# Row transfers for four tiles instead of two, relu z on VectorE, and loads for two supers at a time in a graph network's message pass

**Profile.** How to read it: one execution, slowest core, us unless ns; L and a number is a source line. 1 busy time by engine, 2 the same in 40 slices (tenths; PEclk the granted TensorE clock), 3 DMA queues, 4 the chain that set the end, 5 groups by cost and what they waited for, 6 DMA issues and landing times.

```text
span 4076.2 us, 80154 instructions
## 1 busy us (share of the span) xinstructions
PE 3225.1 (79%) x18852; PEld 2716.0 (67%) x18852; DVE 1805.6 (44%) x3397; ACT 1282.1 (31%) x1874; POOL 3033.8 (74%) x3237
## 2 busy tenths in 40 slices
PE   6788888178888878788787888877788777778787
PEld 5452222078887777777777777877777777777776
DVE  3769999233343333333333333333333333333335
ACT  0638998122222222222222222222222222222224
POOL 7777777777777777777777777777777777777774
PEclk9999999988888787787877877778877888887876
DMA  7855555334344344343433434444343444443432
GB/s 219 301 152 145 143 142 143 110 92 99 88 104 100 88 97 99 89 97 90 96 95 93 97 93 97 97 94 97 93 96 90 96 96 94 97 93 96 96 92 63
DMA packets 296579, 444.10 MB, mean 109 GB/s; under 512 B 139682, under 2 KB 149212, under 8 KB 291844
## 3 DMA queue, kind: packets, MB, share of 16 engines
q1 hardware_dynamic: 181805, 250.37, 20.9%
q0 software_dynamic: 101664, 156.36, 19.7%
q10 hardware_dynamic: 12652, 32.64, 3.1%
HBM read 379.74 MB, written 59.30 MB: 108 GB/s over the span
## 4 chain that ended last, share of the span: by engine, by line
POOL 61%; issue 23%; PE 6%; SPq 4%; DMA 2%; DVE 1%; ACTq 1%; ACT 1%; DVEq 0%; POOLq 0%
POOL G L606 61%; PE ps L922 2%; SPq L361 1%; PE ps L933 1%; DMA G<-tabA,idx_all 1%; ACTq L361 1%; PE ps L842 1%; DMA eaS<-pieces 1%; SPq L399 1%; DVE Hpre L1172 1%; PE ps L906 1%; PE ps L1000 0%; SPq L356 0%; PE ps L925 0%; PE ps L924 0%
## 5 line engine op out<-in xcount | busy, mean ns | idle before, releaser
L606 POOL DMA_INDIRECT G<-tabA,idx_all x3113 | 2937.2, 944 | 970.0 <-issue 964.8
L922 PEld LDWEIGHTS ps<-w3p,rO 97*128 97x128 f32 x6448 | 1233.0, 231 | 73.3 <-issue 21.7
L922 PE MATMUL ps<-w3p,rO 97*128 97x96 f32 x6448 | 1264.5, 334 | 0.0
L933 PE MATMUL ps<-HXb 128*97 128x137 f32 x6448 | 1116.3, 341 | 181.1 <-DVE gacc L1199 160.2
L933 PEld LDWEIGHTS ps<-HXb 128*97 128x97 f32 x6448 | 1029.9, 210 | 204.6 <-DVE gacc L1199 181.4
L1172 DVE TENSOR_TENSOR Hpre<-ps,G 128x768 f32<-128x768 f32 x303 | 290.2, 958 | 1424.5 <-DMA G<-tabA,idx_all 1162.8
L735 ACT ACTIVATE rO<-ps 96x1024 f32<-96x1024 f32 x404 | 411.2, 1018 | 1167.0 <-issue 851.2
L742 ACT ACTIVATE HXb<-Hpre 128x768 f32<-128x768 f32 x403 | 341.1, 846 | 1312.1 <-DVE Hpre L1172 1083.9
L925 PE MATMUL ps<-Bw,rO 120*128 120x96 bf16 x3224 | 743.5, 231 | 0.0
L906 PE MATMUL ps<-eaS,weS 96*96 96x512 bf16 x808 | 291.1, 447 | 501.1 <-DMA eaS<-pieces 300.2
L1159 DVE TENSOR_TENSOR rO<-dlB,ps 120x1024 bf16<-120x1024 bf16 x404 | 491.0, 1215 | 155.9 <-DMA dlB<-dloc_rows 155.7
(11 more groups left out here) (134 smaller groups left out, 1076.4 us busy)
## 6 DMA issues: line engine op xcount, KB each, us to landing
dlB<-dloc_rows SPq DMA_DIRECT2D x404, 240.0 KB
G<-tabA,idx_all POOLq DMA_INDIRECT x3113
GX<-tabA ACTq DMA_DIRECT2D x2560, 0.4 KB
GX<-tabA SPq DMA_DIRECT2D x2560, 0.4 KB
spill<-G SPq DMA_DIRECT2D x80, 384.0 KB, 3.6
Gs<-spill SPq DMA_DIRECT2D x80, 384.0 KB
room<-pieces ACTq DMA_DIRECT2D x101, 288.0 KB
eaS<-pieces SPq DMA_DIRECT2D x404, 72.0 KB
```

Source lines behind the costliest of these rows:

```text
L606: pool.indirect_dma_start(G[:, s % RS, t * C:(t + 1) * C], None, table, bass.IndirectOffsetOnAxis(ap=idx_all[:, s * TS + t:s * TS + t + 1] ...
L922: pe.matmul(o, rE[:, b, t * P:(t + 1) * P], w3p[:, :], start=True, stop=False)
L933: last = pe.matmul(ps[0:C1, 6 + b, 0:HX], HXb[:, b, t, 0:C1], HXb[:, b, t, :], start=(t == 0), stop=(t == TS - 1))
```

**Old kernel.**

| | before |
|---|---|
| time, median of 3 | 4084.68 us (4078.05 to 4085.52) |
| profiled execution | 4078.59 us, span 4076.2 us |
| TensorE matmul busy | 3225.1 us (79%) |
| VectorE busy | 1805.6 us (44%) |
| ScalarE busy | 1282.1 us (31%) |
| GpSimd busy | 3033.8 us (74%) |
| gathers from tabA by GpSimd | 3113 |
| row transfers | 2560 by SyncE, 2560 by ScalarE |
| chain that ended last | GpSimd 61%, issue 23%, TensorE 6%, SyncE's queue 4% |

**Task.**

```python
def mlp(h, W, b, gamma, beta):
    h = relu(h @ W + b)
    mu, var = mean(h, axis=0), mean(square(h - mean(h, axis=0)), axis=0)
    return gamma * (h - mu) * rsqrt(var + 1e-5) + beta

node_feat = mlp(x, W_node, ...)
edge_feat = mlp(edge_attr, W_edge, ...)
message = mlp(concatenate([x[src], x[dst], edge_feat], axis=1), W_msg, ...)
agg = segment_sum(message, dst, num_segments=12500)
out = layernorm(x + agg + node_feat)
```

**Change tried.**

- Four tiles (FT = 4) of the last super of each turn come by row transfers, 512 rows a turn: SyncE has 58 partitions (232 rows, 16 in most steps, from step 2 on), ScalarE 70 (280 rows, from step 0 on). GpSimd gathers the other four tiles.
- relu z moves from ScalarE to VectorE, behind the one-hot oht and ahead of hpre.
- eaS and dlB get four buffers, and one DMA loads two supers; in each step SyncE issues its loads ahead of its row transfers. The offsets into tabB are loaded into registers four at a time.
- The spilled supers are steps 2, 3, 12 and 13; Gs has two buffers, loaded by one DMA.
- To make room, rw, sumR and sumQ lie in parts of other buffers; two engines wait once for stores of tabA before they write there.

```diff
-SPILLED = (1, 6, 11, 16)
+SPILLED = (2, 3, 12, 13)
-FT = 2
-ROW_SPLIT = (0, 64, P)
-FROM = (3, 0)
-ROWS = ((8, 8, 8, 8, 8, 8, 8, 8, 8, 8, 8, 8, 8, 8, 8, 8),
-        (8, 8, 8, 8, 8, 8, 8, 8, 8, 8, 8, 8, 8, 8, 8, 8))
+FT = 4
+ROW_SPLIT = (0, 58, P)
+FROM = (2, 0)
+ROWS = ((16, 16, 16, 8, 16, 16, 8, 16, 16, 16, 8, 16, 16, 8, 16, 16, 8),
+        (16, 16, 16, 16, 16, 16, 16, 16, 12, 16, 16, 16, 16, 16, 16, 16, 16, 12))
-        Gs = sb("Gs", [P, TS * C])
+        Gs = sb("Gs", [P, 2, TS * C])
-        eaS = sb("eaS", [KZ, 2, SE], BF16)
-        dlB = sb("dlB", [KB, 2, SE], BF16)
+        eaS = sb("eaS", [KZ, 4, SE], BF16)
+        dlB = sb("dlB", [KB, 4, SE], BF16)
...
+        def pair_at(i, m):
+            return (4 + m) // 2 % 2, PER // 4 * i + (4 + m) // 4 + 1, (4 + m) % 4
...
-            def load_ea(s, b):
-                sp.dma_start(eaS[0:KS, b, 0:SE], attrs(s * SE, SE)).then_inc(ea_in[b], 16)
+            def load_ea(s, at, n=2):
+                half, _, slot = at
+                sp.dma_start(eaS[0:KS, slot:slot + n, :].rearrange("r b n -> r (b n)"), attrs(s * SE, n * SE))\
+                    .then_inc(ea_in[half], 16)
...
+            def load_pair(i, u, n):
+                sp.wait_ge(z_done, n - 2)
+                load_ea(super_at(i, u), pair_at(i, u))
+                sp.wait_ge(oht_done, n - 2)
+                load_dl(super_at(i, u), pair_at(i, u))
...
             def load_spilled(s):
-                sp.dma_start(Gs[:, :], spill[bass.ds(s, 1), :, :].rearrange("o p n -> (o p) n")).then_inc(gs_in, 16)
+                sp.dma_start(Gs[:, :, :], spill[bass.ds(s, 2), :, :].rearrange("s p n -> p s n")).then_inc(gs_in, 16)
...
                 for u in range(PER):
                     n, b, s = PER * i + 3 + u, (u + 1) % 2, super_at(i, u)
-                    sp.wait_ge(z_done, n - 1)
-                    load_ea(s, b)
-                    sp.wait_ge(oht_done, n - 1)
-                    load_dl(s, b)
+                    if u == 0:
+                        load_pair(i, u, n)
                     sp.wait_ge(hmm_done, n - 1)
-                    load_bw(s, b)
-                    if spilled_step(u + 1):
+                    if not spilled_step(u) and ring_step(u) % 4 == 0:
+                        group = firsts(s)
+                    load_bw(s, b, None if spilled_step(u) else group[ring_step(u) % 4])
+                    if u % 2 and u < PER - 1:
+                        load_pair(i, u + 1, n + 1)
+                    if spilled_step(u + 1) and u % 2:
                         sp.wait_ge(hpre_done, n - 2)
                         load_spilled(super_at(i, u + 1))
                     fetch_rows(sp, 0, mybir.EngineType.SP, i, u)
...
-            def relz(s, b):
-                act.wait_ge(z_done, s + 1)
-                act.activation(rE[0:C, b, :], ps[0:C, 0:2, :].rearrange("c b n -> c (b n)"), ACT.Relu)\
-                    .then_inc(relz_done, 1)
...
-                        relz(n + 1, 1 - b)
                         act.wait_ge(scat_done, n - 1)
                         relh(n, b, not spilled_step(u))
                         fetch_rows(act, 1, mybir.EngineType.Activation, i, u)
...
+            def relz(s, b):
+                dve.wait_ge(z_done, s + 1)
+                dve.tensor_scalar(rE[0:C, b, :], ps[0:C, 0:2, :].rearrange("c b n -> c (b n)"), 0.0, None, ALU.max)\
+                    .then_inc(relz_done, 1)
...
                         dve.wait_ge(hmm_done, n)
-                        oht(n + 1, 1 - b, turn_at(i, u + 1))
+                        oht(1 - b, pair_at(i, u + 1))
+                        relz(n + 1, 1 - b)
                         dve.wait_ge(hx_done, n - 1)
```

More of the change, by code:

```diff
@@ L115, in gnn_kernel @@
         idx = sb("idx", [P, 2], I32)
-        base = sb("base", [1, NS + 1], I32)
+        base = sb("base", [1, NS + 2], I32)[0:1, 1:NS + 2]
         ident = sb("ident", [P, P])
@@ L134, in gnn_kernel @@
         col = sb("col", [C, 16])
-        rw = sb("rw", [C1, 9, C])
-        sumR = sb("sumR", [C, NCH])
-        sumQ = sb("sumQ", [C, NCH])
+        rw = rO[0:C1, 3, SE - 9 * C:SE].rearrange("c (k n) -> c k n", k=9)
+        assert 3 * SE + SE - 9 * C >= NT + TS
+        sumR, sumQ = Hpre[0:C, 0, 0:NCH], Hpre[0:C, 1, 0:NCH]
         nsR = sb("nsR", [C, NQS])
@@ L498, in _, with load_dl, firsts, load_bw @@
                 sp.wait_ge(spilled[b], 16 * (NE // RS))
-            def load_ea(s, b):
-                sp.dma_start(eaS[0:KS, b, 0:SE], attrs(s * SE, SE)).then_inc(ea_in[b], 16)
[L504 to L509, removed]
-                sp.dma_start(Bw[:, b, :], tabB[bass.ds(first * 3, KB), :]).then_inc(bw_in[b], 16)
+            dloc_flat = dloc_rows.rearrange("(o s) n -> o (s n)", o=1)
+            def load_ea(s, at, n=2):
+                half, _, slot = at
+                sp.dma_start(eaS[0:KS, slot:slot + n, :].rearrange("r b n -> r (b n)"), attrs(s * SE, n * SE))\
+                    .then_inc(ea_in[half], 16)
+            def load_dl(s, at, n=2):
+                half, _, slot = at
+                sp.dma_start(dlB[:, slot:slot + n, :].rearrange("w b n -> w (b n)"),
+                             dloc_flat[0:1, bass.ds(s * SE, n * SE)].to_broadcast([KB, n * SE])).then_inc(dl_in[half], 16)
+            def firsts(s):
+                _, values = nc.values_load_multi_w_load_instructions(
+                    base[0:1, bass.ds(s, 4)], engines=[mybir.EngineType.SP], min_val=0, max_val=N,
+                    skip_runtime_bounds_check_because="dst holds numbers of nodes, N in the padding")
+                return values
+            def load_bw(s, b, first=None):
+                if first is None:
+                    first = sp.value_load(base[0:1, bass.ds(s, 1)], min_val=0, max_val=N)
+                sp.dma_start(Bw[:, b, :], tabB[bass.ds(first * 3, KB), :]).then_inc(bw_in[b], 16)
+            def load_pair(i, u, n):
[3 more added lines that the diff above has]
+                load_dl(super_at(i, u), pair_at(i, u))
             def load_spilled(s):
-                sp.dma_start(Gs[:, :], spill[bass.ds(s, 1), :, :].rearrange("o p n -> (o p) n")).then_inc(gs_in, 16)
+                sp.dma_start(Gs[:, :, :], spill[bass.ds(s, 2), :, :].rearrange("s p n -> p s n")).then_inc(gs_in, 16)
             sp.wait_ge(ea_zero_set, 2)
@@ L520, in _ @@
                 sp.wait_ge(b_out[k], 16 * len(range(k, QB, 3)))
+            load_ea(NE, pair_at(0, -3), 1)
+            load_dl(NE, pair_at(0, -3), 1)
+            load_ea(NE + 1, pair_at(0, -2))
+            load_dl(NE + 1, pair_at(0, -2))
             for n in range(3):
[L522 to L527, removed]
                 if n == 2:
@@ L546, in _ @@
                     fetch_rows(sp, 0, mybir.EngineType.SP, i, u)
[L548 to L551, removed]
+            sp.wait_ge(z_done, NS - 2)
+            load_ea(NS, pair_at(NIT, 0), 1)
+            sp.wait_ge(oht_done, NS - 2)
+            load_dl(NS, pair_at(NIT, 0), 1)
             sp.wait_ge(flag_done, 1)
@@ L578, in _ @@
                 sp.wait_ge(y_out[k], 16 * (QT + (k == 0)))
-            sp.wait_ge(ea_in[1], 16 * turn_at(NIT, 0))
-            sp.wait_ge(dl_in[1], 16 * turn_at(NIT, 0))
+            sp.wait_ge(ea_in[0], 16 * pair_at(NIT, 0)[1])
+            sp.wait_ge(dl_in[0], 16 * pair_at(NIT, 0)[1])
         @block.gpsimd
@@ L719, in _ @@
                 load_attrs(k)
+            for b in range(4):
+                act.wait_ge(a_out[b], 16 * (QT + (b == 0)))
             for c in range(NCH):
@@ L745, in _ @@
             act.wait_ge(st_sq, NCH)
-            relz(0, 0)
-            relz(1, 1)
             relh(0, 0)
             act.wait_ge(hmm_done, 1)
-            relz(2, 0)
             relh(1, 1)
             act.wait_ge(hmm_done, 2)
-            relz(3, 1)
             act.wait_ge(scat_done, 1)
@@ L899, in _, with zmm, xt_tiles @@
             pe.matmul(ps[C:C1, 2, 0:C], col[:, 1:2], w3[:, :], start=True, stop=True).then_inc(const_done, 1)
-            def zmm(s, b, n):
-                pe.wait_ge(ea_in[b], n * 16)
+            def zmm(at):
+                half, n, slot = at
+                pe.wait_ge(ea_in[half], n * 16)
                 for k in range(2):
-                    last = pe.matmul(ps[0:C, k, :], weS[:, :], eaS[:, b, 512 * k:512 * k + 512],
+                    last = pe.matmul(ps[0:C, k, :], weS[:, :], eaS[:, slot, 512 * k:512 * k + 512],
                                      start=True, stop=True)
                 last.then_inc(z_done, 1)
-            def xt_tiles():
+            def xt_tiles(g):
                 for t in range(TS):
-                    last = pe.matmul(ps[0:C, t // 4, (t % 4) * P:(t % 4 + 1) * P], Gs[:, t * C:(t + 1) * C], ident[:, :],
+                    last = pe.matmul(ps[0:C, t // 4, (t % 4) * P:(t % 4 + 1) * P], Gs[:, g, t * C:(t + 1) * C], ident[:, :],
                                      start=True, stop=True)
@@ L938, in _ @@
             pe.wait_ge(ones_set, 2)
-            zmm(0, 0, 1)
+            zmm(pair_at(0, -3))
```

(45 more changed lines are left out.)

**Effect.** New time over old: 1.0754, so slower.

The changed kernel takes 4387.15 us (median, 4380.71 to 4408.62) against 4084.0 us: 1.0754 times as long, 95% interval 1.072 to 1.0787. It is slower by 303 us, where 46 us less were forecast. The profiled execution took 4380.71 us, with a span of 4378.9 us.

The account below looks back on a forecast made before the run. GpSimd's issue of gathers was taken to bound the long loop, with the added rows off the path: 4084.7 - 50 (fewer gathers) + 4 (longer tail) = 4038 us, 8 times in 10 between 4026 and 4072 us.

Parts of the forecast that it names:

- The gain: GpSimd in the long loop: two gathers fewer in each of 20 turns, 40 x 1.256 = 50 us, all on the path.
- a longer tail: Steps with 16 rows on ScalarE: consumers follow GpSimd less closely, so 4 us of the saving are taken back.
- the size of SyncE's work: SyncE's queue, each turn: 232 rows at some 0.40 us each take 91 us; with its loads about 115 us.
- The 115 us: SyncE's rows and loads in one turn, taken to fit off the path in a turn of 155.5 us.
- a step with 16 rows: ScalarE's queue: such a step lasts about 7.4 us, close to the mean of 7.8 us.
- The rival in the prediction: Row issue on ScalarE or SyncE stretches a turn to 161 us, ending near 4150 us; slower was given 0.10.

**Why the prediction was wrong: SyncE's queue became the bound.**

The main cause: SyncE issues 232 row transfers in each turn (20 supers of 1024 edges), these and its loads fill its queue for most of the turn, and the loads of edge attributes and targets for the next supers leave late behind them. With half of SyncE's rows left out and all else as changed, the kernel took 4045.5 us instead of 4387.15 us. With half of ScalarE's rows left out it took 4360.7 us.

- **The gain was there, but hidden.** The forecast took two gathers of 1.256 us out of each of 20 turns, 50 us, less 4 us for a longer tail. A gather takes 943 to 944 ns before and after. With half of SyncE's rows left out the kernel is 34 us faster than the kernel before beside it; GpSimd then waits 16.8 us in all for free buffers, against 4.9 us before. So this part is borne out in the main, though by a kernel that leaves out rows: no run shows the gain with all 512 rows of a turn fetched.

- **The step that failed: the size of SyncE's work.** The prediction put SyncE at 91 us a turn for its rows and 115 us with its loads. It took 3.15 us for 8 rows, about 0.4 us a row, from the timeline, which shows the transfers only, and put the register loads at nothing. Ahead of each group stands one, 1.2 us for 16 rows and some 0.75 us for 8. A group of 16 takes 8.04 us from its register load to the next work, and a group of 8 takes 4.27 us (2029.29 to 2033.56 us). Twelve groups of 16 and five of 8 make 118 us for rows alone, 27 us more than forecast.

- **The same step compared means.** The 115 us were held against a turn of 155.5 us. But rows go out in 17 of the 20 steps only; the next turn's rows can't start before the last super of this turn has used their buffer. In the turn from 1917.26 to 2087.98 us, those 17 steps took 150.5 us (1934.4 to 2084.9), and the rest, ahead of the first row step and behind the last, 20.2 us. Together that is 170.7 us, over the 155.5 us that the forecast gave GpSimd. Up to 1947 us the chain that ended last goes over the first loads, TensorE and a gap of 6.88 us at the end of VectorE's loop. From 1947.4 to 2084.9 us it is SyncE's queue and its gaps between instructions alone (L526, L509 and L514 are its loads):

```profile
by line: SPq L361 46.6%; issue 24.2%; SPq L356 12.7%; SPq L509 5.4%; SPq L526 5.3%; SPq L514 2.8%; SPq L518 1.2%; SPq L525 1.0%; SPq L559 0.4%; SPq L535 0.4%
```

- **Late loads, not late rows.** VectorE waited 336 us for the targets' load from 1240 to 3800 us, against 21 us before, and 0 with half of SyncE's rows. The addition of the fetched rows itself did not wait for them: its 20 executions show no wait. Within a step the loads go out ahead of the rows, but they still stand behind the rows of the step before. The paired loads work when SyncE has time: with two tiles by rows and all else as changed, the wait for the targets' load is 4.9 us and the kernel takes 4082.5 us, as before.

- **What the prediction didn't have: the first two turns.** They cost 78 of the 303 us. There the spilled rows still have to be multiplied, and TensorE waits for a copy on ScalarE which stands behind 16 row transfers: 32.8 us in these two turns (830 to 1237 us), against 4.3 us before (830 to 1157 us). The timeline of ScalarE in the second turn shows it: relu h, 16 rows, and only then the copy L781; TensorE's next instruction starts at 1077.04 us, after a wait of 5.27 us for it.

```profile
1068.47 0.85 ACT L761 ACTIVATE HXb<-Hpre 128x768 f32<-128x768 f32 x1 [7.39 <-PE ps L947]
1069.84 6.00 ACTq L361 DMA_DIRECT2D GX<-tabA  x16
1075.96 1.02 ACT L781 ACTIVATE rO<-ps 96x1024 f32<-96x1024 f32 x1 [6.64 <-issue]
```

  With half of ScalarE's rows left out these two turns took 366 us instead of 407 us, with half of SyncE's 391 us, and with both halved, as two tiles by rows, 326 us (329 us before). So both queues have a part here. With half of SyncE's rows the loss is made up later: turns 3 to 19 took 151.3 us each, less than 124 gathers need (156 us), which GpSimd can only have gathered ahead.

- **ScalarE was sized well enough.** The forecast gave a step with 16 rows 7.4 us on ScalarE; it takes about 7.7 us (rows from 1943.36 to the next at 1951.02 us). Its register load of 1.2 us was left out too, but mostly runs beside relu h: the load starts at 1949.7 us, relu h at 1949.65 us. In turns 3 to 19 half of its rows taken away gained nothing, 171.2 us against 170.05 us.

- **The rival in the prediction was the right one, and was given a tenth.** It said that row issue on ScalarE or SyncE would stretch a turn to 161 us and end near 4150 us. (Its supers of 8.1 us instead of 7.4 us don't fit its turns: 20 of 8.1 us are 162 us, and 158 us are 7.9 us each.) The mechanism came about on SyncE; the turn is 170 us.

- **SyncE's share of the cost has a slope.** With 16 of its 232 rows a turn left out, 7.5 us of SyncE's time, the kernel took 4265.9 us and turns 3 to 19 were 6.3 us shorter each: five sixths of that time was on the path.

- **TensorE's clock explains little of it.** Its mean granted clock from 1240 to 3800 us was 0.77 of full speed, between its levels of 1.2 and 2.4 GHz, against 0.80 before. TensorE holds 11% of the chain that ended last, 480 us, so 4% of it, some 20 us, is an estimate of what this can cost.

The Trainium skill's page "DMA: Bandwidth & Descriptors", section "Issuing engines are not separate DMA queues", says that issuing from several engines saves only the sequencer's time for starting DMAs, "which is usually small relative to the DMA itself". In this trace the time for starting adds up to the bound: 0.50 us a row of 384 bytes with its register load, 118 us of a turn of 170 us. How long the transfer of one row itself takes, the trace doesn't show.

**What to carry to other kernels.**

Size a queue that issues many small DMAs from the start of one group to the start of the next work, register loads included, and compare that sum with the stretch in which the groups may be issued, not with the whole turn. Then ask what else stands in that queue: here loads of the next supers did, and their lateness was most of the cost. Moving work from a bound engine to a queue that looks idle (no busy time) can move the bound, as it did here.

**What the runs showed of the hardware.**

VectorE lost up to 8.0 us at the loop's end of the changed kernel, where the kernel before never had more than 0.9 us in the same wait (1240 to 3800 us; total, times, longest; before, then changed).

```profile
DVE room L1198 <- issue: 77.2, 155, 0.9
```

```profile
DVE room L1220 <- issue: 218.8, 278, 8.0
```

In the chain of waits of the turn that begins at 1917 us, 6.88 us pass at that point between one turn's last instruction of VectorE and the next turn's first, and 2.87 us at the same point of SyncE. With half of SyncE's rows it is up to 8.2 us too, and that kernel is faster than the one before, so this isn't the main cause. But in the changed kernel it stands in that chain, and what it costs there is open. With two tiles by rows and the same relu z on VectorE it was at most 3.8 us, so relu z alone doesn't make the 8.0 us; the rest of the reason is open. The Trainium skill's page "Runtime: NRT & Kernel Launch", section "Instruction fetch mechanics", says that a taken branch to code outside the two pages at hand waits for a fetch; the gap at the loop's end would fit that, but no run here isolates it.

A relu of 96x1024 float32 from PSUM takes VectorE 1214 ns; ScalarE's took 1018 ns.
